# Register tables of a graph kernel: packed words against rows of sixteen bytes, and the order of gather and add

### What is the reference?

```python
agg = jax.ops.segment_sum(x[src], dst, num_segments=n_nodes)             # first and second sum
agg = jax.ops.segment_sum(h2[src, rel_type] * norm, dst, ...)            # relation sums
agg = jax.ops.segment_sum(gate * h[dst] * (cw * mj)[:, None], src, ...)  # third sum, gated
rst = jax.ops.segment_sum(soft_label[src] * a[:, None], dst, ...)        # fourth sum, softmax
```

### Which lines change?

The tables are no longer packed words. VectorE writes three tables of bytes, and the keys phase copies them into four tables with a row of sixteen bytes for each step. A row holds the tiles of the unit to be gathered in this step and the tiles and PSUM banks of the unit to be added. Every step loads one row into sixteen registers, with no shifts or masks; the place of an add is worked out from tile and bank by two multiplications and an addition. In each step of the four sums the add now comes ahead of the gather. The relation sums load two rows of sixteen in each step.

```diff
-    pe.reg_load(s.unit_regs[slot * WORDS:(slot + 1) * WORDS], table[0:1, bass.ds(unit * WORDS, WORDS)])
-def field(nc, value, n, bits, most):
-    if n:
-        value = value // (1 << n * bits)
-    return nc.s_assert_within(value % (1 << bits), 0, most, ...)
+def load_row(s, pe, table, row, slot=0):
+    pe.reg_load(s.unit_regs[slot * ROW:(slot + 1) * ROW], table[0:1, bass.ds(row * ROW, ROW)])
+def tile_at(s, pe, n):
+    return pe.snap(s.unit_regs[n], min_val=0, max_val=TILES - 1)
+def place_at(nc, s, pe, n, bank):
+    place = tile_at(s, pe, n) * PITCH + pe.snap(s.unit_regs[bank], min_val=0, max_val=BANKS - 1) * (512 - PER_BANK * PITCH)
+    return nc.s_assert_within(place, 0, PLACE_MAX, ...)
...
                 def gather(i, ahead, u):
                     b, h = u % 3, u // 3
-                    load_unit(s, pe, s.tabs[0], i * 6 + (ahead * 6 + u), u)
-                    tiles = src_tiles(nc, s, pe, u)
...
-                                             s.xp[:, bass.ds(tiles[c * Q + q], 1), :], start=q == 0, stop=q == Q - 1)
+                                             s.xp[:, bass.ds(tile_at(s, pe, c * Q + q), 1), :], start=q == 0, stop=q == Q - 1)
...
-                    places = dst_places(nc, s, pe, u)
                     for c in range(UN):
-                        place = places[c]
+                        place = place_at(nc, s, pe, 8 + c, 8 + UN + c)
...
                     for u in range(6):
+                        load_row(s, pe, s.tab_sum, i * 6 + (u + 2))
+                        add(i, u)
                         if not (final and u > 3):
                             gather(i, (u + 2) // 6, (u + 2) % 6)
-                        add(i, u)
...
                     for n in range(2):
-                        load_unit(s, pe, s.tabs[0], unit + n, h * 2 + n)
-                    near = [tile for n in range(2) for tile in src_tiles(nc, s, pe, h * 2 + n)]
-                    own = [tile for n in range(2) for tile in dst_tiles(nc, s, pe, h * 2 + n)]
+                        load_row(s, pe, s.tab_rel, unit + n, n)
...
-        s.unit_regs = [nc.tensor.alloc_register(f"unit{n}") for n in range(6 * WORDS)]
+        s.unit_regs = [nc.tensor.alloc_register(f"unit{n}") for n in range(2 * ROW)]
```

More of the change, by code:

```diff
@@ L12 @@
 I32 = mybir.dt.int32
+U8 = mybir.dt.uint8
 N = 3125
@@ L48 @@
 ROWS = SLOTS * P
-WORDS = 4
-TILE_BITS = 5
-PLACE_BITS = 12
+ROW = 16
+AHEAD = 2
+BACK = 3
 UC = -(-UNITS // P)
@@ L362, in count_phase @@
         d_f = sb("d_f", [P, UC * UN * Q])
-        bank_i = sb("bank_i", [P, UC * UN * Q], I32)
-        bank_f = sb("bank_f", [P, UC * UN * Q])
+        d_bank = sb("d_bank", [P, UC * UN * Q], I32)
+        s_bank = sb("s_bank", [P, UC * UN * Q], I32)
         s_f = sb("s_f", [P, UC * UN * Q])
[L366 to L369, removed]
+        scaled = sb("scaled", [P, UC * UN * Q])
+        unit_s = sb("unit_s", [P, UC, 8], U8)
+        unit_d = sb("unit_d", [P, UC, 8], U8)
+        unit_p = sb("unit_p", [P, UC, 2 * UN * Q], U8)
         d_lin = sb("d_lin", [P, UC * UN], I32)
@@ L391, in _ @@
                 sp.wait_ge(s_tabs, 1)
-                for n in range(2):
-                    sp.dma_start(d.tabs[n].rearrange("(p w) -> p w", p=P), tab[n][:, :, :].rearrange("p c w -> p (c w)")).then_inc(s_out, 16)
+                for dram, tile in ((d.unit_s, unit_s), (d.unit_d, unit_d), (d.unit_p, unit_p)):
+                    sp.dma_start(dram.rearrange("(p w) -> p w", p=P), tile[:, :, :].rearrange("p c w -> p (c w)")).then_inc(s_out, 16)
                 sp.dma_start(d.chunk_d.rearrange("(p w) -> p w", p=P), d_lin[:, :]).then_inc(s_out, 16)
-                sp.wait_ge(s_out, 48)
+                sp.wait_ge(s_out, 64)
             @block.tensor
@@ L417, in _ @@
                 dve.memset(blank[:, :], 0.0)
+                dve.memset(unit_s[:, :, :], 0)
+                dve.memset(unit_d[:, :, :], 0)
                 steps.done(dve.tensor_copy(iota_t[:, :], s.iota[:, 0:TILES]))
@@ L446, in _ @@
                 steps.done(dve.tensor_scalar(blk[:, :], blk[:, :], 1.0, None, ALU.subtract))
-                steps.done(dve.tensor_scalar(off_f[:, :], blk[:, :], 41.0, None, ALU.mult))
-                steps.done(dve.tensor_copy(blk_i[:, :], off_f[:, :]))
+                steps.done(dve.tensor_scalar(scaled[:, :], blk[:, :], 41.0, None, ALU.mult))
+                steps.done(dve.tensor_copy(blk_i[:, :], scaled[:, :]))
                 steps.done(dve.tensor_scalar(d_i[:, :], blk_i[:, :], 10, None, ALU.logical_shift_right))
@@ L452, in _ @@
                 steps.done(dve.scalar_tensor_tensor(s_f[:, :], d_f[:, :], -float(TILES), blk[:, :], ALU.mult, ALU.add))
[L453 to L460, removed]
@@ L461, in _ @@
-                per_chunk = lambda t: t[:, :].rearrange("p (c n q) -> p c n q", n=UN, q=Q)[:, :, :, 0]
[L462 to L477, removed]
@@ L478, in _ @@
-                for n in range(2):
-                    pack(tab[n][:, :, UN], tiles, TILE_BITS)
+                per_chunk = lambda t: t[:, :].rearrange("p (c n q) -> p c n q", n=UN, q=Q)[:, :, :, 0]
+                for value, bank in ((d_f, d_bank), (s_f, s_bank)):
+                    steps.done(dve.tensor_scalar(scaled[:, :], value[:, :], 13.0, None, ALU.mult))
+                    steps.done(dve.tensor_copy(bank[:, :], scaled[:, :]))
+                    steps.done(dve.tensor_scalar(bank[:, :], bank[:, :], 6, None, ALU.logical_shift_right))
@@ L480, in _ @@
+                dve.tensor_copy(unit_s[:, :, 0:UN * Q], blocks(s_f))
+                dve.tensor_copy(unit_d[:, :, 0:UN], per_chunk(d_f))
+                dve.tensor_copy(unit_d[:, :, UN:2 * UN], per_chunk(d_bank))
+                dve.tensor_copy(unit_p[:, :, 0:UN * Q], blocks(s_f))
+                dve.tensor_copy(unit_p[:, :, UN * Q:], blocks(s_bank))
                 dve.tensor_copy(d_lin[:, :].rearrange("p (c n) -> p c n", n=UN), per_chunk(d_f)).then_inc(s_tabs, 1)
@@ L759, in keys_phase @@
         s_in = [sem(f"in{g}") for g in range(SEGS)]
-        s_turn, s_lanes, s_weight, s_tab = (sem(n) for n in ("turn", "lanes", "weight", "tab"))
+        s_turn, s_lanes, s_weight, s_tab, s_blank = (sem(n) for n in ("turn", "lanes", "weight", "tab", "blank"))
         s_out = [sem(f"out{r}") for r in range(RING)]
@@ L767, in _ @@
                     sp.dma_start(s.edge[:, g * SEG:(g + 1) * SEG, :], fields[:, g * SEG:(g + 1) * SEG, :]).then_inc(s_in[g], 16)
-                for n in range(2):
-                    sp.dma_start(s.tabs[n][:, :], row_of(d.tabs[n][0:UNITS * WORDS])).then_inc(s_tab, 16)
+                unit = lambda dram, width, used: dram.rearrange("(a c w) -> a c w", a=1, w=width)[:, 0:UNITS, 0:used]
+                rows = lambda table, back, lo, hi: table[:, :].rearrange("a (c w) -> a c w", w=ROW)[:, back:back + UNITS, lo:hi]
+                sp.wait_ge(s_blank, 1)
+                for table, back in ((s.tab_sum, AHEAD), (s.tab_soft, AHEAD + BACK), (s.tab_rel, 0)):
+                    sp.dma_start(rows(table, 0, 0, 8), unit(d.unit_s, 8, 8)).then_inc(s_tab, 16)
+                    sp.dma_start(rows(table, back, 8, 16), unit(d.unit_d, 8, 8)).then_inc(s_tab, 16)
+                sp.dma_start(rows(s.tab_gate, AHEAD + BACK, 0, 12), unit(d.unit_p, 12, 12)).then_inc(s_tab, 16)
+                sp.dma_start(rows(s.tab_gate, 0, 12, 16), unit(d.unit_d, 8, 4)).then_inc(s_tab, 16)
                 for g in range(SEGS):
@@ L777, in _ @@
                     sp.wait_ge(s_out[r], 48 * (SEGS // RING))
-                sp.wait_ge(s_tab, 32)
+                sp.wait_ge(s_tab, 128)
             @block.scalar
@@ L799, in _ @@
                     last.then_inc(s_turn, 1)
+            @block.vector
+            def _(dve):
+                for table in (s.tab_sum, s.tab_gate, s.tab_soft, s.tab_rel):
+                    last = dve.memset(table[:, :], 0)
+                last.then_inc(s_blank, 1)
 def open_sums(pe, s, acc):
@@ L820, in add_sums @@
     return last
-def load_unit(s, pe, table, unit, slot):
-    pe.reg_load(s.unit_regs[slot * WORDS:(slot + 1) * WORDS], table[0:1, bass.ds(unit * WORDS, WORDS)])
-def unit_word(s, pe, slot, word):
-    return pe.snap(s.unit_regs[slot * WORDS + word], min_val=0, max_val=(1 << 30) - 1)
-def field(nc, value, n, bits, most):
-    if n:
-        value = value // (1 << n * bits)
[L836 to L856, removed]
+def load_row(s, pe, table, row, slot=0):
[4 more added lines that the diff above has]
+    place = tile_at(s, pe, n) * PITCH + pe.snap(s.unit_regs[bank], min_val=0, max_val=BANKS - 1) * (512 - PER_BANK * PITCH)
+    return nc.s_assert_within(place, 0, PLACE_MAX, skip_runtime_bounds_check_because="the bank is that of the tile")
 def chunked(row):
@@ L929, in _ @@
                 open_sums(pe, s, acc)
-                gather(0, 0, 0)
-                gather(0, 0, 1)
+                for u in range(AHEAD):
+                    load_row(s, pe, s.tab_sum, u)
+                    gather(0, 0, u)
                 with pe.Fori(0, TURNS - 1) as i:
```

(33 more changed lines are left out.)

### What does the profiler show before the change?

How to read it: one execution, slowest core, us unless ns; L and a number is a source line. 1 busy time by engine, 2 the same in 40 slices (tenths; PEclk the granted TensorE clock), 3 DMA queues, 4 the chain that set the end, 5 groups by cost and what they waited for, 6 DMA issues and landing times. The chain is left out here.

```text
span 8171.7 us, 149163 instructions
## 1 busy us (share of the span) xinstructions
PE 5826.3 (71%) x31049; PEld 3517.6 (43%) x31055; DVE 3918.6 (48%) x13832; ACT 2078.9 (25%) x6254; POOL 2597.1 (32%) x3473
## 2 busy tenths in 40 slices
PE   1777772777776777776777777655777777677777
PEld 1555441444444444444555555433444444344443
DVE  6544441222222222221777777655555555655555
ACT  0222220111111111111444444432222222222222
POOL 0777771000000000000777777642222222222222
PEclk9655665555555555555555555555555555555555
DMA  7111118111110111100665555793111111000100
GB/s 181 40 39 38 39 37 47 33 32 33 32 33 25 33 32 33 32 32 28 149 147 146 145 146 145 124 103 62 51 50 47 51 50 47 29 32 32 33 32 28
DMA packets 709968, 500.09 MB, mean 61 GB/s; under 512 B 435165, under 2 KB 620966, under 8 KB 709800
## 3 DMA queue, kind: packets, MB, share of 16 engines
q1 hardware_dynamic: 579428, 444.43, 20.4%
q0 software_dynamic: 62464, 51.45, 5.5%
q10 hardware_dynamic: 68036, 3.70, 0.9%
HBM read 407.85 MB, written 91.05 MB: 61 GB/s over the span
## 5 line engine op out<-in xcount | busy, mean ns | idle before, releaser
L1441 POOL DMA_INDIRECT rels_rows<-table_r,rels_stage x1134 | 1135.3, 1001 | 3172.2 <-ACT rels_stage L1491 2862.5
L904 PE MATMUL sum_rows<-xp,sum_hot_t 128*128 x4536 | 1029.2, 304 | 502.1 <-issue 496.4
L964 DVE TENSOR_SCALAR sum_hot_d<-iota_b,edge 128x128 bf16<-128x128 bf16 x2268 | 392.8, 249 | 1590.6 <-PE sum_acc L918 1590.6
L1039 PE MATMUL sum_acc<-sum_msg,sum_hot_e 128*128 128x98 bf16 x3402 | 885.9, 260 | 46.3 <-issue 14.9
L904 PEld LDWEIGHTS sum_rows<-xp,sum_hot_t 128*128 128x128 bf16 x4536 | 473.4, 104 | 996.8 <-issue 593.5
L945 ACT CAST sum_msg<-sum_rows 128x441 bf16<-128x441 f32 x756 | 400.8, 530 | 1899.0 <-PE sum_rows L904 1899.0
L744 POOL DMA_INDIRECT sorted<-sort_edge,sort_at x816 | 783.1, 960 | 279.5 <-issue 249.3
L1468 PE MATMUL rels_acc<-rels_scaled,rels_hot_d 128*128 128x48 f32 x2268 | 527.5, 416 | 423.7 <-ACT rels_scaled L1503 421.5
L1041 PE MATMUL sum_acc<-sum_msg,sum_hot_e 128*128 128x49 bf16 x3402 | 749.5, 220 | 0.0
L1026 PE MATMUL sum_rows<-xp,sum_hot_t 128*128 x2268 | 516.4, 304 | 256.9 <-DVE sum_full L1159 153.3
L1468 PEld LDWEIGHTS rels_acc<-rels_scaled,rels_hot_d 128*128 128x128 f32 x2268 | 498.1, 330 | 453.1 <-issue 453.1
(11 more groups left out here) (343 smaller groups left out, 8378.3 us busy)
## 6 DMA issues: line engine op xcount, KB each, us to landing
sum_keys<-lane_row SPq DMA_DIRECT2D x504, 288.0 KB
rels_weights<-weight_row SPq DMA_DIRECT2D x189, 384.0 KB
rels_keys_s<-lane_row SPq DMA_DIRECT2D x189, 192.0 KB
rels_keys_d<-lane_row SPq DMA_DIRECT2D x189, 192.0 KB
sorted<-sentinel SPq DMA_DIRECT2D x9, 3528.0 KB, 28.9
gates<-rels_gate_out SPq DMA_DIRECT2D x189, 147.0 KB, 2.1
sum_full<-gates SPq DMA_DIRECT2D x378, 73.5 KB
rels_gate<-sorted SPq DMA_DIRECT2D x189, 144.0 KB
```

The source lines that it names most:

```text
L904: last = pe.matmul(rows[b][:, c * WIDE:(c + 1) * WIDE], hot_t[h][q][:, b * UN + c, :], s.xp[:, bass.ds(tiles[c * Q + q], 1), :], start=q = ...
L964: last = dve.tensor_scalar(hot_d[h][:, c, :], s.iota_b[:, :], s.edge[:, bass.ds(i * TURN + (h * HALF + c), 1), LANE_D], None, ALU.is_equal)
L1039: pe.matmul(acc[:, bass.ds(place, PITCH)], hot_e[h][q][:, b * UN + c, :], msg[u][:, c, 0:PITCH], start=False, stop=False, skip_group_check ...
L1441: pool.indirect_dma_start(rows[h][:, u, :], None, d.table_r, bass.IndirectOffsetOnAxis(ap=stage[h][:, u:u + 1], axis=0)).then_inc(s_rows[h ...
```

### What were the times without the change?

| | before |
|---|---|
| median time, two runs | 8187.58 us |
| time of the profiled execution | 8173.43 us |
| its span | 8171.7 us |
| mean granted TensorE clock | 0.526 |
| PE busy | 5826.3 us (71%) |
| PEld busy | 3517.6 us (43%) |
| DVE busy | 3918.6 us (48%) |
| POOL busy | 2597.1 us (32%) |
| ACT busy | 2078.9 us (25%) |

### Faster or slower?

The kernel now needs 71.9% more time.

The changed kernel takes 14,076.06 us (two runs, 14,075.75 and 14,076.38) against 8,187.58 us before: a ratio of 1.719, with a 95% interval from 1.712 to 1.727. It is 5,888 us slower.

What follows compares the result with a forecast made beforehand. TensorE's own queue was taken to set the pace in the sums: +0.45 us a unit, 680 us over 1,512 units, plus 120 us for the relation sums, gave 8,188 + 800 = 8,990 us; predicted 9,000, range 7,850 to 10,000.

Steps and rivals of the forecast that it cites:

- TensorE's own queue sets the pace in the sums: In the four sums phases TensorE idles 0.54 to 0.99 us ahead of each gather and waits for nothing but issue.
- 512 us before the gathers: Third and fourth sums: idle time of 257 + 255 us, counted within 1,014 us over all 1,512 gathers.
- the price of the longer load: Each step's load, filling sixteen registers instead of four, grows from 0.42 us to 0.21 + 0.84 = 1.05 us.
- 0.42 us: Estimated part of the gap before a gather that is the four-register load, half fixed and half by the register.
- The gain by the order: In the sums, a load put behind the gather's longer run of matmuls is better hidden, by 0.18 us a unit.
- Unpacking against place arithmetic: In the sums, removing the unpacking saves an estimated 0.15 us a unit; multiplications for the places add 0.15 us.
- The relation sums: Two rows loaded in each of 189 steps, partly hidden behind 2.8 us of adds; counted as 120 us more.
- The way to the other side: A load costs the same whatever its length; only about 0.2 us a unit of hiding is gained: 7,900 us; faster 0.33.

### Why was the prediction wrong?

The direction was right and the size was not: 9,000 us was forecast, at most 10,000, and 14,076 were measured.

- **The main cause of the loss** is the register load. A load of four words took 332 ns in the trace of the kernel before; a load of sixteen bytes takes 3,787 ns, and in the first sum TensorE stands still for 4.0 us of each step meanwhile. With the rows and the order kept but each row of sixteen bytes loaded as four words again, the kernel took 9,325.84 us, so 4,750 of the 5,888 us went with that, although the unpacking came back. Of the 1,153 us that this kernel's span is longer than that of the kernel before, 840 are longer and more numerous register instructions, which take tile and bank out of words and multiply for each place; no run took them away by themselves.
- **That TensorE's own queue sets the pace in the sums** was right. The loss appears as idle time of TensorE that is marked almost wholly as issue, and the busy times of the other engines stayed as they were. In the first sum the queue stood still between two of its records for more than 0.15 us only twice, before and after the change. In the third and fourth sums the prediction counted 512 us before the gathers as issue although 230 of them are marked as waits for VectorE. Here too the queue set the pace: between its records in these two sums it stood still that long only eight times before the change, 8 us in all, and the fourth sum then lost as much as the first.
- **The step that failed is the price of the longer load.** The prediction read 0.42 us for a load of four out of the gap before a gather, and took half of it as fixed and half as paid by the register, which made 1.05 us of sixteen. With the sixteen registers filled in pieces of different sizes, a load measured 54 to 75 ns of fixed cost and then 64 ns for each register filled from a word, or 233 ns for each filled from a byte. The fixed part was about a third of the 0.21 us that were assumed, and that the elements had become bytes was not priced at all. Filled from sixteen words, the registers took 1.10 us, close to the prediction's 1.05 by luck, since the fixed part that was too large (0.21 us) and the price of a register that was too small (0.84 us over sixteen, 53 ns each, against 64) made up for each other; filled from bytes they took 3.79.
- **The 0.42 us need not have been an estimate.** The profile's page doesn't count register loads as busy, but the trace has a record for each, which an answer for the load's line shows: 332 ns, in 1,890 loads. The prediction split the gap by reasoning instead of reading it.
- **The gain by the order** (0.18 us a step, 272 us over 1,512 steps) did not come. The kernel before with the order alone changed took 0.14% less, about 10 us. In the first two sums the gap before the gathers fell by 46 us and the one before the adds grew by 48.
- **Unpacking against place arithmetic** was put at nothing on balance (0.15 us saved, 0.15 added). It saved more: the first, second and fourth sums lost 1,209 to 1,215 us where 378 longer loads cost 1,306, so about 0.25 us a step were given back. The gather's six matmuls took 1.00 instead of 1.38 us, and the register instruction before each of them has a median of 53 ns instead of 127. The third sum, which works out six places in a step, gave nothing back (1,332 us lost). The prediction looked for the unpacking in the gap alone and called it little there. Most of it lies between the matmuls, inside TensorE's busy time: in the first sum of the kernel before, the queue's register instructions took 491 us and its register loads 125.
- **The relation sums** were put at 120 us and lost 932. Two loads now take 7.6 us, where a step took 9.0 us in all (1,700.9 us over 189 steps). Only the first of them runs beside the adds, for 2.0 us at the median, the second beside nothing: TensorE idles 1,202 us ahead of the matmuls behind them, where it idled 105 before. The register instructions gave 323 us back here (587 to 265 us).
- **The way to the other side**, a load that costs the same whatever its length, fell: the cost is proportional to the number of registers, but for the fixed 54 to 75 ns.

The Trainium skill, "Runtime: NRT & Kernel Launch", section "Instruction fetch mechanics", puts a register load at about 200 ns a register even in bulk. The runs agree that a load is paid by the register, but the loads here come from SBUF and measured 64 ns for a word and 233 ns for a byte, and here the measurement decides.

### What carries over to other kernels?

Where matmuls take their addresses from registers, the engine's queue is a resource like any other, and its records (register loads, register arithmetic) can be asked for by line although the busy time leaves them out; price a change of a table by them. A register load is paid by the register, and by the kind of element: do not load bytes one by one, since here a byte cost 233 ns and a word 64. Whether to pack fields into words is then a matter of counting: a word saved is 64 ns, while the register instruction before a gather's matmul had a median of 127 ns with unpacking and 53 without. With the same fields the first sum took 1,391 us packed by fours and 1,337 us (one run) with a word each; the kernel before, which packs places that are already worked out, took 1,138. Where the queue sets the pace, the order of its work can be worth little: here it was 10 us of 8,174.

### What did the runs show of the hardware that was not expected?

- Filling a register from a byte in SBUF costs 233 ns, from a 32-bit word 64 ns, over some 54 and 75 ns for each load; both are straight lines, over 2 to 16 bytes and over 4 to 16 words.
- The same 4,536 gather matmuls show 1,029.2 us of busy time with the unpacking before each and 743.7 us without it. So a group's busy time can hold time in which the queue works out addresses, and a change to registers alone can move it; one matmul has 303 or 304 ns in both.
- With each row loaded as four words, the profile names ScalarE's cast as what ended 627 us of TensorE's idle time in the first two sums, though in the first sum the queue stood still for only 3.4 us there: a releaser that the profile infers can be the engine that merely ended last.
